# Turned inputs moved to the ends of their ticks, and rotated keys in two buffers, in a pipelined two-attention kernel

### What does this kernel compute?

```python
# _layernorm, _L0_xattn_ref, moe_forward, _L1_xattn_ref, _L1_ffn_ref, cut down
x = x + attn0(norm(x), ctx)   # softmax over the 32 largest scores of each row, then @ V, @ Wo
x = x + moe(norm(x))          # 8 experts of 352 hidden units, 2 per token, plus one shared expert
x = x + attn1(norm(x), ctx)   # queries and keys rotated (rope), full softmax, @ V, @ W_o
x = x + mxffn(norm(x))        # input and weight rounded to blocks of 32 on an fp6 grid, @ W.T + bias
```

### Which lines change?

The turn of the first half of the expert inputs (`xeT0`, tick 14), the turn of the second norm (`xn2T`, tick 23) and the projection of its queries (`q1`, tick 24) move on TensorE and ScalarE from the `work` of their ticks to the ends of them. The second half of the expert inputs (`xeT1`, tick 15) stays in `work`; the first expert product now comes behind it on TensorE, and ScalarE copies the second half out ahead of the first hidden units. The rotated keys `K1` get a second buffer, alternating by batch, and GpSimd sums them in tick 18 instead of tick 26.

```diff
--- before.py
+++ after.py
@@ -149,7 +149,7 @@
         QB0 = [sb(f"QB0_{h}", [P, (H0_COLS, H1_COLS)[h]]) for h in (0, 1)]
         QB1 = [sb(f"QB1_{h}", [P, (H0_COLS, H1_COLS)[h]]) for h in (0, 1)]
         K0 = [sb(f"K0_{q}", [P, KC, KEYS]) for q in (0, 1)]
-        K1 = sb("K1", [P, KC, KEYS])
+        K1 = [sb(f"K1_{q}", [P, KC, KEYS]) for q in (0, 1)]
         V0 = [sb(f"V0_{q}", [P, NKC, NH, VW]) for q in (0, 1)]
         V1 = [sb(f"V1_{q}", [P, NKC, NH, VW]) for q in (0, 1)]
         KP, KS = sb("KP", [P, KC, KEYS]), sb("KS", [P, KC, KEYS])
@@ -184,7 +184,7 @@
         HR = [sb(f"HR{n}", [P, PER_UP, TOK], BF16) for n in range(3)]
         H2 = sb("H2", [P, NE * NHC, TOK], BF16)
 
-        WQW = [x.rearrange("p c k -> p (c k)")[:, 0:KC * DM] for x in (KP[:, :, :], KS[:, :, :], K1[:, :, :])]
+        WQW = [x.rearrange("p c k -> p (c k)")[:, 0:KC * DM] for x in (KP[:, :, :], KS[:, :, :], K1[1][:, :, :])]
         WQW.append(H2[:, :, :].rearrange("p c n -> p (c n)")[:, 0:2 * KC * DM].bitcast(F32))
         HS, HS2 = sb("HS", [P, NHC, TOK]), sb("HS2", [P, NHC, TOK])
         qs = sb("qs", [P, 3, 2 * NB])
@@ -542,7 +542,7 @@
                     wait(pe, e1_ready, b.n(NT, max(t - 1, 0)))
                     if t == 1 and st.batch(1):
                         pe.wait_ge(e0_ready, NT * BATCH)
-                scores(s1_bank(st, t), QB1, K1, t).then_inc(s1_full, 1)
+                scores(s1_bank(st, t), QB1, K1[b.par], t).then_inc(s1_full, 1)
 
             def expert_up(st, u):
 
@@ -567,6 +567,33 @@
                     last = mm(PB[0:TOK, 0:DM], H2[0:hn, x, :], w_down[0:hn, e, h, :], start=False, stop=(x == NE * NHC - 1))
                 if u == len(UPS) - 1:
                     last.then_inc(B.full, 1)
+
+            def experts_in(st, half):
+
+                mid = st.batch(1)
+                bank, ps = ((A, PA), (B, PB))[half]
+                bank.wait_free(pe, st, f"xeT{half}")
+                pe.wait_ge((xe0_ready, xe1_ready)[half], mid.n(1, 1))
+                o = ps[:, :].bitcast(BF16)
+                for e in range(EH):
+                    for c in range(KC):
+                        n = e * KC + c
+                        last = nc.tensor.transpose(o[:, n * TOK:(n + 1) * TOK], XE[:, half * EH + e, c * P:(c + 1) * P],
+                                                   ident16[0:TOK, 0:TOK])
+                last.then_inc(bank.full, 1)
+
+            def second_norm(st, k):
+
+                mid = st.batch(1)
+                if k == 23:
+                    pe.wait_ge(xn_ready[2], mid.n(1, 1))
+                    transposed(A, PA, st, "xn2T", XN[2])
+                if k == 24:
+                    A.wait_read(pe, st, "xn2T")
+                    A.wait_free(pe, st, "q1")
+                    for m in range(KC):
+                        last = project(lambda c: XNT[2][:, c, :], lambda c: W["wq1"][:, c, m * P:(m + 1) * P], PA[:, m * TOK:(m + 1) * TOK])
+                    last.then_inc(A.full, 1)
 
             def work(st, k):
 
@@ -636,18 +663,8 @@
                             last = project(lambda c: XNT[0][:, c, :], lambda c: W["wq0"][:, c, m * P:(m + 1) * P], PA[:, m * TOK:(m + 1) * TOK])
                         last.then_inc(A.full, 1)
                 if mid:
-                    if k in (14, 15):
-                        half = k - 14
-                        bank, ps = ((A, PA), (B, PB))[half]
-                        bank.wait_free(pe, st, f"xeT{half}")
-                        pe.wait_ge((xe0_ready, xe1_ready)[half], mid.n(1, 1))
-                        o = ps[:, :].bitcast(BF16)
-                        for e in range(EH):
-                            for c in range(KC):
-                                n = e * KC + c
-                                last = nc.tensor.transpose(o[:, n * TOK:(n + 1) * TOK], XE[:, half * EH + e, c * P:(c + 1) * P],
-                                                           ident16[0:TOK, 0:TOK])
-                        last.then_inc(bank.full, 1)
+                    if k == 15:
+                        experts_in(st, 1)
                     if k == 13:
                         values(B, PB, st, "v1_2", "wv1", 2, ctxT1).then_inc(B.full, 1)
                     if k == 16:
@@ -658,16 +675,6 @@
                             mm(PB[0:TOK, 0:DM], HS2[0:hn, h, :], sw_down[0:hn, h, :], start=(h == 0), stop=False)
                     for u in DOWNS.get(k, ()):
                         expert_down(st, u)
-                if mid:
-                    if k == 23:
-                        pe.wait_ge(xn_ready[2], mid.n(1, 1))
-                        transposed(A, PA, st, "xn2T", XN[2])
-                    if k == 24:
-                        A.wait_read(pe, st, "xn2T")
-                        A.wait_free(pe, st, "q1")
-                        for m in range(KC):
-                            last = project(lambda c: XNT[2][:, c, :], lambda c: W["wq1"][:, c, m * P:(m + 1) * P], PA[:, m * TOK:(m + 1) * TOK])
-                        last.then_inc(A.full, 1)
                 if tail:
                     if k == 25:
                         pe.wait_ge(xd_ready, tail.n(1, 1))
@@ -700,9 +707,9 @@
                                 scores0(prep, t)
                         elif att0 and t < NT:
                             scores0(att0, t)
+                    work(st, k)
                     if mid and k == FIRST_UP:
                         expert_up(st, 0)
-                    work(st, k)
                     if k % 2 == 0 and k not in (LAST_AT, 4):
                         weighted0(st, k)
                     if mid and FIRST_UP <= k < FIRST_UP + len(UPS) - 1:
@@ -726,6 +733,10 @@
                         weighted0(st, k)
                     elif att1 and k % 2 == 0 and k // 2 < NT and att0:
                         scores1(st, k // 2)
+                    if mid and k == FIRST_UP - 1:
+                        experts_in(st, 0)
+                    if mid and k in (23, 24):
+                        second_norm(st, k)
 
             pe.wait_ge(zeroed, N_ZEROED)
             pe.wait_ge(c_cleared, 1)
@@ -773,6 +784,20 @@
                 n = len(UPS[u])
                 wait(act, h_ready, st.batch(1).n(len(UPS), max(u - 2, 0)))
                 read(A, st, f"up{u}", [(HR[u % 3][:, 0:n, :], PA[:, 0:n * TOK].rearrange("p (c n) -> p c n", c=n), None)], ACT.Relu)
+
+            def experts_in(st, half):
+
+                bank, ps = ((A, PA), (B, PB))[half]
+                read(bank, st, f"xeT{half}", [(XET[:, half * EH:(half + 1) * EH, :, :].rearrange("p e c n -> p (e c n)"),
+                                             ps[:, :].bitcast(BF16)[:, 0:EH * KC * TOK], None)])
+
+            def second_norm(st, k):
+
+                if k == 23:
+                    read_tokens(A, PA, st, "xn2T", XNT[2])
+                if k == 24:
+                    wait(act, qb1_ready, st.batch(1).n(KC))
+                    read(A, st, "q1", [(QR[:, 0, :, :].rearrange("p c n -> p (c n)"), PA[:, 0:KC * TOK], None)])
 
             def work(st, k):
 
@@ -824,12 +849,8 @@
                         read_tokens(A, PA, st, "q0", QT, bq0)
                 if mid:
                     if k == FIRST_UP:
+                        experts_in(st, 1)
                         hidden_units(st, 0)
-                    if k in (14, 15):
-                        half = k - 14
-                        bank, ps = ((A, PA), (B, PB))[half]
-                        read(bank, st, f"xeT{half}", [(XET[:, half * EH:(half + 1) * EH, :, :].rearrange("p e c n -> p (e c n)"),
-                                                     ps[:, :].bitcast(BF16)[:, 0:EH * KC * TOK], None)])
                     if k == 13:
                         read_values(B, PB, st, "v1_2", V1[mid.par], 2)
                     if k == 13:
@@ -844,12 +865,6 @@
                         square(st, len(UPS) - 2)
                     if k == FIRST_UP + 4:
                         square(st, len(UPS) - 1)
-                if mid:
-                    if k == 23:
-                        read_tokens(A, PA, st, "xn2T", XNT[2])
-                    if k == 24:
-                        wait(act, qb1_ready, mid.n(KC))
-                        read(A, st, "q1", [(QR[:, 0, :, :].rearrange("p c n -> p (c n)"), PA[:, 0:KC * TOK], None)])
                 if tail and k == 25:
                     read_tokens(B, PB, st, "xqT", XNT[3])
                 if st.off == 0 and k in (3, 7, 11, 15):
@@ -1224,7 +1243,11 @@
                             linked(chain[0])
                             for h in range(KC):
                                 by_head(QB1, h, QR[:, 0, h, :], qb1_ready)
-                                nc.gpsimd.tensor_tensor(K1[:, h, :], KP[:, h, :], KS[:, h, :], ALU.add).then_inc(k1_ready, 1)
+                        if k == 18:
+                            wait(gp, s1_full, mid.n(NT, -NT))
+                            linked(chain[0])
+                            for h in range(KC):
```

(1 more changed line is left out.)

### What did one profiled run look like?

How to read it: one execution, slowest core, us unless ns; L and a number is a source line. 1 busy time by engine, 2 the same in 40 slices (tenths; PEclk the granted TensorE clock), 3 DMA queues, 4 the chain that set the end, 5 groups by cost and what they waited for, 6 DMA issues and landing times.

```text
span 1198.1 us, 26004 instructions
## 1 busy us (share of the span) xinstructions
PE 1016.4 (85%) x8388; PEld 698.1 (58%) x8388; DVE 1020.5 (85%) x3185; ACT 758.8 (63%) x1690; POOL 759.6 (63%) x1096
## 2 busy tenths in 40 slices
PE   4668788989989998988989998998989899888873
PEld 3335566666656666665656666665666666555642
DVE  3889898989899898989989898898989898996333
ACT  2655567576766667675766767575676767666641
POOL 3735654676767757675766767576776767665651
PEclk9879899999999999999999999999999999999997
DMA  6500000001000000100000000100000010000000
GB/s 205 170 2 29 17 24 23 17 14 36 14 20 29 21 17 16 34 14 23 27 21 30 14 23 15 30 20 21 29 20 18 14 36 14 7 26 8 13 8 7
DMA packets 25839, 33.83 MB, mean 28 GB/s; under 512 B 3394, under 2 KB 23146, under 8 KB 25706
## 3 DMA queue, kind: packets, MB, share of 16 engines
q1 hardware_dynamic: 25706, 32.18, 8.8%
HBM read 22.97 MB, written 1.64 MB: 21 GB/s over the span
## 4 chain that ended last, share of the span: by engine, by line
PE 56%; DVE 21%; issue 11%; ACT 6%; POOL 5%; DMA 0%; SPq 0%; POOLq 0%; DVEq 0%; another core or an unknown queue 0%; ACTq 0%
PE PA L424 16%; PE PB L424 9%; DVE V L1091 9%; PE TB L461 8%; PE S L424 7%; DVE R L1112 7%; PE C L424 5%; PE S0a L424 4%; PE S0b L424 4%; ACT XE L839 2%; POOL XN L1164 2%; DVE nb L1021 2%; PE PA L485 1%; DVE stats L927 1%; POOL rstd L1160 1%
## 5 line engine op out<-in xcount | busy, mean ns | idle before, releaser
L1112 DVE MATCH_REPLACE8 R<-V,R 128x361 f32<-128x361 f32 (+1 forms) x624 | 319.6, 520 | 0.0
L1091 DVE MAX8 V<-R 128x8 f32<-128x361 f32 (+1 forms) x624 | 301.3, 521 | 2.5
L1183 POOL TENSOR_TENSOR WT<-E,ER 128x361 f32<-128x361 f32 (+1 forms) x208 | 198.6, 956 | 131.3 <-ACT ER L762 131.3
L740 ACT ACTIVATE PT<-TB 128x384 f32<-128x384 f32 (+1 forms) x416 | 198.8, 478 | 109.8 <-PE TB L461 109.3
L424 PE MATMUL S<-K,QB 128*128 128x361 f32 (+1 forms) x424 | 166.0, 479 | 14.5 <-POOL K L1227 11.6
L1021 DVE TENSOR_REDUCE nb<-S 128x1 f32<-128x361 f32 (+1 forms) x196 | 101.9, 520 | 86.9 <-PE S L424 86.9
L461 PE MATMUL TB<-ident_sb,WT 128*128 128x128 f32 (+1 forms) x624 | 107.5, 282 | 27.1 <-POOL WT L1183 25.4
L762 ACT ACTIVATE ER<-R,nb 128x361 f32<-128x361 f32 (+1 forms) x208 | 123.0, 594 | 1.5 <-DVE R L1112 1.5
L901 ACT ACTIVATE E<-S,nb 128x361 f32<-128x361 f32 (+1 forms) x196 | 110.4, 563 | 14.8 <-DVE nb L1021 13.3
L461 PE MATMUL TB<-ident_sb,E 128*128 128x128 f32 (+1 forms) x624 | 105.2, 278 | 12.9 <-issue 5.5
L1197 POOL TENSOR_SCALAR nb<-V 128x1 f32<-128x1 f32 (+1 forms) x208 | 38.0, 192 | 119.6 <-DVE V L1091 105.2
(11 more groups left out here) (165 smaller groups left out, 2184.1 us busy)
## 6 DMA issues: line engine op xcount, KB each, us to landing
ctxT<-in_ctxT SPq DMA_DIRECT2D x32, 361.0 KB, 3.2
KS<-KP SPq DMA_DIRECT2D x32, 180.5 KB, 2.2
PT<-in_w_up SPq DMA_DIRECT2D x4, 704.0 KB, 5.8
PT<-in_w_down SPq DMA_DIRECT2D x8, 256.0 KB, 3.7
Xin<-in_x SPq DMA_DIRECT2D x16, 100.0 KB
QR<-QR SPq DMA_DIRECT2D x32, 50.0 KB, 1.8
out<-X SPq DMA_DIRECT2D x16, 100.0 KB
PT<-in_w_down SPq DMA_DIRECT2D x8, 96.0 KB, 3.9
```

The source lines that it names most:

```text
L740: last = nc.scalar.activation(dst, src, func if bias is None else ACT.Identity, **({} if bias is None else {"bias": bias}))
L1091: ins = nc.vector.max(out=V8[0:n, q, r, :], in_=src)
L1112: ins = nc.vector.match_replace(out=r_of(t)[0:n, :], in_to_replace=V8[0:n, q, r, :], in_values=src, imm_value=GONE)
L1183: nc.gpsimd.tensor_tensor(WT[q][0:n, 0:KEYS], E[q][0:n, :], ER[q][0:n, :], ALU.subtract).then_inc(w0_ready, 1)
```

### How fast was the old version?

| | before |
|---|---|
| time, median of 3 | 1200.12 us (1199.69 to 1203.99) |
| the profiled execution's own time | 1199.89 us |
| its span in the profile | 1198.1 us |
| busy: TensorE, VectorE | 1016.4 us (85%), 1020.5 us (85%) |
| busy: ScalarE, GpSimd | 758.8 us (63%), 759.6 us (63%) |
| mean granted TensorE clock | 0.962 |

### What was expected?

VectorE and TensorE were taken to bound the steady steps together. Expert part +1.2 us, norm and queries -0.6, keys even, GpSimd sums +0.1: +0.7 us in 16 steps, about +11 us, giving 1211 us, range 1178 to 1236.

### What happened to the run time?

Run time went up by 3.1%.

The changed kernel takes 1240.7 us (median of six runs, 1231.38 to 1248.86) against 1200.88 us before: a ratio of 1.0313, 95% interval 1.0258 to 1.0367, so 3.1% slower. The profiled execution took 1231.38 us, the quickest of the six; its trace shows some four fifths of the difference of the medians. Four of the other five were longer at a lower mean granted clock (1248.86 us at 0.938, this one 0.947).

What follows compares the result with a forecast made beforehand.

Steps and rivals of the forecast that it cites:

- That the move gains at most 0.1 us in tick 14: Tick 14: scores follow the weights' turn, which needs ScalarE's exponential, so moving the first expert turn gains at most 0.1 us.
- That the expert part costs 1.2 us a step: Ticks 14 to 16: 0.51 us turn in TensorE's full queue, plus 0.83 us ScalarE copy, less 0.1: +1.2 us a step.
- That moving the norm and the queries gains 0.6 us a step: Ticks 23 and 24: scores before queries remove VectorE's 1.94 us wait, most returning before the output product: -0.6 us.
- That most of the 1.94 us comes back ahead of the output product: End of step: the same matmuls still precede the output product, so its 0.56 us wait grows by most of 1.94 us.
- That the rotated keys come out even, with 0.1 us more for their sums on GpSimd,: Keys leave the step's end but the queries' chain starts later: even; two more GpSimd sums in mid-step: +0.1 us.
- The rival that the waits of 0.97 and 1.94 us would go and stay gone: Strongest other case: both VectorE waits vanish for good, 16 x 2.9 us less, 1154 us; faster overall was given 0.30.

### Why the kernel became slower, and where the prediction was wrong

The forecast was slower, by 0.7 us a step to about 1211 us, range 1178 to 1236; the kernel took 1240.7 us, 3.1% more than before, outside the range. A step of the profiled executions grew from 68.54 to 71.04 us, by 2.50 us.

**Main cause.** Moving the turns of the expert inputs makes the loss, and by the steps of the traces the larger part of that loss is TensorE's clock, which fell to about half of full speed behind a longer idle stretch. With the two expert turns, their copies and the first expert product back in their old places the kernel took 1198.7 us (0.998 of before), and a step 68.29 us, 2.75 us less than in the changed kernel. Of these 2.75 us, 0.98 us stand in steps in which the clock doesn't fall (69.25 us with the expert part moved, 68.27 us without); the other 1.77 us come with the falls of the clock. In the changed kernel it fell behind tick 14, where the first of these turns had stood, in nine of eleven steps, before the change in none. The loss has two pieces.

- *The first expert turn moved away from tick 14: 2.1 points.* With this half alone put back the kernel took 1208.5 us (1.0105 against 1.0313). At least half of it is the clock. The turn used to split a stretch in which TensorE could not go on anyway: the scores behind it need a turn of weights whose exponential ScalarE makes only after its four expert scalings (1.69 us). With the turn gone from there, TensorE stood for 2.00 us in one piece instead of 1.22 us, the granted clock then fell to 0.52, and scores and products of the next 4 us took up to twice as long. When three products that nobody reads filled that stretch, the clock stayed at 1.00 there and the kernel took 1222.1 us, 1.04 points less, give or take 0.6. The turn itself, now in the full queue behind the scores, is 0.43 us a step (69.25 less 68.82, both without a fall), about 0.6 points.
- *The order of tick 15: 1.25 points.* With that order alone left of the expert part the kernel took 1208.5 us (1.0105 against 0.998). ScalarE copies the second expert half (0.84 us) ahead of the hidden units, so the second expert product waits 0.95 us instead of 0.38 us. That is 0.55 us a step without a fall; the rest of its 0.99 us comes with falls in tick 24 in three of eleven steps.

The Trainium skill, page "TensorE: Matmul & The Clock Gate", section "What's actually happening", describes two states, 1.2 GHz when the engine has been idle and 2.4 GHz when it has been busy, with the slow one as the default. The trace agrees: 0.50 to 0.52 of full speed in stretches of 2 us behind the idle time, and 1.00 in steps without a fall.

**Step by step.**

1. *That the move gains at most 0.1 us in tick 14* was right. VectorE's wait there was 0.97 us before and 0.96 us after; the scores hang on ScalarE's exponential and not on the expert turn. The Trainium skill, page "PSUM — Partial Sum Buffer", section "Engine vs sequencer instructions", calls ScalarE's queue strictly first in, first out. The trace agrees: the exponential whose inputs were long there starts at 600.23, behind the scalings and a copy.
2. *That the expert part costs 1.2 us a step* is the step that failed: it measured 2.75 us (71.04 less 68.29). Its own terms were about right where the clock didn't fall: the turn 0.43 us against 0.4 us, the copy 0.55 us against 0.83 us (TensorE already had 0.38 us of idle time there, which the forecast put at nothing), 0.98 us in all. The term left out, put at nothing without a reason, is the clock: the sum priced every product at full speed. It was worth the other 1.77 us, and filling the idle stretch alone gave back 1.03 us of it (71.04 less 70.01). The trace of the kernel before had the sign of it: the queries' projection at 2.00 us behind an idle stretch of 1.63 us (1.11 us in a step without the fall, with the keys alone changed). That the idle stretch of tick 14 grows when the turn leaves it follows from the prediction's own rows.
3. *That moving the norm and the queries gains 0.6 us a step* was wrong on the average. With them and the keys' change but the expert part undone a step was 68.29 us, with the keys alone 68.19 us: 0.1 us more, too little to tell from zero in single executions. In the whole time it is 0.65 points, the larger part in the first and last steps. With the rest of the change in place, putting them back changed nothing (1239.9 against 1240.7 us). That most of the 1.94 us comes back ahead of the output product was right: 1.27 us of it did. But the forecast took the 1.94 us for a steady price of the order, and its row stands in a step in which the clock fell. There the move does gain about what was forecast (1.27 less 1.94). In steps where the clock did not fall the old order cost only 0.60 us, and the move loses: 68.27 us a step against 67.67 us.
4. *That the rotated keys come out even, with 0.1 us more for their sums on GpSimd,* was wrong: with the keys alone the kernel took 1191.5 us, 0.85% faster than before. TensorE's waits for the keys, 11.6 us in all, went away, and GpSimd's sums in tick 18 delayed nobody. Steps 3 and 4 together came to -0.25 us a step (68.29 less 68.54) against the forecast's -0.5 us, so the error of the sum is nearly all in step 2.

In steps without a fall the pieces add up: keys -0.10, norm and queries +0.60, order of tick 15 +0.55, the first turn +0.43, together +1.48 us. The step grew by 2.50 us; the other 1.02 us is what the falls of the clock cost more than before the change.

The rival that the waits of 0.97 and 1.94 us would go and stay gone (1154 us) fell: the first did not go, and the second came back elsewhere.

Not settled: filling the stretch of tick 14 with three products left six of eleven steps with a fall in ticks 23 to 26, against four without the filling, so its 1.04 points are only part of what the clock costs. That the rest of the 1.77 us is the clock too is read from sorting the steps of single executions. It fits the run with five longer products placed later in that stretch (1251.5 us): the clock fell in one of its eleven steps, and a step, less the 2.61 us that it kept VectorE waiting longer, was 1.66 us below the changed kernel's; no run with the expert part moved kept the clock up throughout without delaying the work. Why the same idle time, 2.00 us or 1.63 us, brings the clock down in some steps and not in others wasn't tried.

### What carries over to other kernels?

Before a piece of work is moved out of an engine's waiting time, ask what the wait behind it hangs on: if it is a queue that the move doesn't shorten, the move takes nothing from the path and lengthens the idle stretch. On TensorE price such a stretch twice, once as a wait and once for the products behind it at half clock; here the turn that stood in it, and even unread products that fit into it, paid. Before a wait in a trace is taken as the price of an order, look at it in several steps and at the clock in each: the wait of 1.94 us was 0.60 us in steps without a fall. And test the parts of a bundled change one by one: here the part that was least looked at, a second buffer, was the one that gained, and it was hidden by the others.

### What did the runs show of the hardware?

Behind idle stretches of 2.00 us in the changed kernel the granted clock fell to about half for some 4 us (0.52 from 602 to 604, 0.63 from 604 to 606) in nine of eleven steps, and not in the other two. With products of 1.78 us in that stretch it stayed at 1.00 behind it in all eleven. With the keys alone changed, an idle stretch of 1.63 us ahead of the second norm's turn was followed by a fall in four of eleven steps of one execution. A float32 product of 361 columns stands in the trace as two records of about 0.3 us, and five of them took 3.30 us.
